# Router logits computed inside the first feed-forward stage instead of in rounds of their own

## The chip, the cores and the metric

One program on one core of a Trainium2 chip. The metric is the time of one execution on the device in microseconds (us). The core has a matmul engine (PE, TensorE), a vector engine (DVE), an activation engine (ACT, ScalarE), a general engine (POOL, GpSimd) and a queue engine that only issues transfers (SP). Each runs its own instruction list and waits for the others on semaphores.

## The reference, cut to what matters

8192 tokens of width 128 (32 sequences of 256) go through two layers, all in float32.

```python
xn = layernorm(x)
x = x + attention0(xn) + fp4_ffn(xn)      # first layer
xn = layernorm(x)
logits = xn @ wg.T + bg                   # 8 experts, router of the second layer
vals, idx = top_k(logits, 2)              # then softmax over the two
x = x + attention1(xn) + sum over e of weight[:, e] * expert_e(xn)
```

attention1 multiplies its scores by `exp(-|distance_decay| * |i - j|)`. The two layernorms of the second layer are without gain and offset. So a logit is `rstd * (x . (wg - mean(wg))) + bg`: the router's weights can be centred once, and the mean of x then drops out.

## The kernel before, in words

x stays in on-chip memory as 64 tiles of 128 tokens (NT = 64) or 32 batches of 256 (NB = 32). The stages follow one another, each a block at whose end all engines meet:

1. Loads and the first attention (two blocks, lines 248 to 605). SP issues w_lr, att_sb, then the chunks of xT and x. PE waits for the first two (line 355), takes the column means of w_lr (line 357), DVE subtracts them (line 304), and then PE projects xT (line 342).
2. The first feed-forward layer (the block up to line 914), batch by batch in a software pipeline. For batch b: DVE quantizes the normed tokens, POOL finishes, PE transposes them into X_BANK (`turn_x`, L858), ACT copies them (`copy_xqT`, L808), PE multiplies (`gate_up`, L867), ACT takes the silu (L814), DVE forms the hidden rows (L686) and quantizes them (L627 to L634), POOL finishes (L639, L641), PE transposes (`turn_h`, L878), ACT copies (L821, L822), PE projects down (`down`, L890), and DVE adds the result to x (`add_ffn`, L718) and takes its statistics (L722). One step of the loop holds work of four batches; two steps make a body, and there are 16 bodies. PE runs in each step `gate_up(b+1)`, `turn_h(b-1)`, `turn_x(b+3)`, `down(b-1)`. `pairs` writes the first body and the last two out and loops over the others. After the last batch `ln_finish` (L120 to L130) turns the statistics into mean and rstd, with ACT's square root (L135) between.
3. Routing (one block, lines 970 to 1162). First eight rounds over four batches each: DVE norms the tokens (`norms`, L221), PE transposes them (L1032), ACT copies the transposed rows (L1015) and puts the normed rows into y (L1016), PE multiplies with wgt (L1039), and DVE adds bgb (`logits`, L1068). PE waits ahead of the first round for eight transfers, the last of them wgt, bgb and dd (line 1025). Then one chain on DVE: integer tables made by POOL are turned to floats, and the distances are scaled (L1087 to L1094); the two best experts of each token (L1098 to L1110); the gates (L1112 to L1118); PE counts with `tri` and `ones` (L1044, L1045); a running sum over tiles (L1123 to L1128); the slots (L1130 to L1137); padding rows and the table of expert tiles (L1139 to L1162).
4. The second attention over all 32 batches, PE's list written out slot by slot, with the expert tiles beside it in 23 of them, and the sums to the output. It starts when all of stage 3 is done; POOL starts with scattering the rows (L1841).

Of the kernel before, what the change touches and what calls it, by code (L numbers as in the profile page):

```python
# [12 lines left out]
P = 128  # L13
# [27 lines left out]
def build(nc, h, h_t, w_lr_t, att, wf_t, ln_gamma, ln_beta, w_gate_up, w_down, w_qkv_t, qk_bias, v_bias,  # L41
# [14 lines left out]
    with ctx:  # L56
# [188 lines left out]
        with nc.Block() as block:  # L245
            @block.sync
            def _(sp):
# [11 lines left out]
                sp.dma_start(att_sb[:, :], att).then_inc(lr_loaded, 16)  # L259
                load_xT(0)  # L260
# [75 lines left out]
            def _(pe):  # L336
# [18 lines left out]
                pe.wait_ge(lr_loaded, 32)  # L355
                pe.wait_ge(consts_ready, 1)
                pe.matmul(bank[6][:, 0:2 * D], part_of[:, :], w_lr[:, :], start=True, stop=True).then_inc(wm_ready, 1)
# [247 lines left out]
        xqT, hqT = ring("f_xqT", S), ring("f_hqT", 2 * DC * P)  # L605
# [5 lines left out]
        D_BANK, X_BANK = bank[6], bank[7]  # L611

# [47 lines left out]
        with nc.Block() as block:  # L660
# [124 lines left out]
            def _(act):  # L785
# [18 lines left out]
                def copy_xqT(b, j):  # L804
                    act.wait_ge(xqT_full, b + 1)
                    if at_least(b, 2):
                        act.wait_ge(gu_ready, b - 1)
                    act.activation(xqT[j][:, :], X_BANK[:, 0:S], ACT.Copy).then_inc(xqT_copied, 1)  # L808
# [16 lines left out]
                def step(b, j):  # L825
# [4 lines left out]
                    if at_most(b, NB - 4):  # L830
                        copy_xqT(b + 3, 1 - j)
# [16 lines left out]
                copy_hqT(NB - 1, 1)  # L848
                ln_sqrt(act, var_ready, std_ready, 3)

            @block.tensor
            def _(pe):
                def turn_x(b, p, j):
                    pe.wait_ge(fx_quant, p + 1)
                    if at_least(b, 1):
                        pe.wait_ge(xqT_copied, b)
                    for k in range(2):
                        mm = pe.transpose(X_BANK[:, k * P:(k + 1) * P], xq[:, j * S + k * D:j * S + (k + 1) * D], ident[:, :])  # L858
                    mm.then_inc(xqT_full, 1)
# [22 lines left out]
                def down(b, j):  # L882
# [9 lines left out]
                    mm.then_inc(ffn_ready, 1)  # L892

                def step(b, p, j):
# [4 lines left out]
                    if at_most(b, NB - 4):  # L899
                        turn_x(b + 3, p + 1 + j, 1 - j)  # L900
                    if at_least(b, 1):
                        down(b - 1, 1 - j)
# [29 lines left out]
        xnR = [sbr(f"xnR{j}", [P, S]) for j in range(RU)]  # L932
# [1001 lines left out]
```

## Time and profile before

| | us |
|---|---|
| median of 3 runs | 1706.35 (1706.29 to 1714.68) |
| the profiled execution, its own time | 1712.89 |
| its span, first to last instruction | 1711.1 |
| loads and first attention | 0 to about 150 |
| first feed-forward stage, with its tail | about 150 to 489.6 |
| routing | 490.1 to 573.7 |
| second attention and experts | 574.2 to 1711.1 |

The profile is of one execution. Its busy times are per engine, and an idle stretch is put down to what ended it. The granted clock of PE is a share of its full 2.4 GHz: 0.50 is 1.2 GHz.

### The profile page before, as it was taken

Reading aid. Unit: us, or ns where it says so; the run is one execution under the profiler, and the core shown is the slowest. Engines: PE = TensorE matmul, PEld = TensorE weight load, DVE = VectorE, ACT = ScalarE, POOL = GpSimd, SP = SyncE. Lnnn points to the kernel's source line nnn. Section 1 sums busy time; section 2 is a strip of 40 time slices with the busy share of each in tenths; the row PEclk is TensorE's granted clock in tenths of the full one; section 3 lists DMA queues with packets and bytes.
Section 4 is the critical chain, followed back from the end, with each engine's and each line's share of the span. In section 5 each row is a group of like instructions: output and inputs, shape, how many; then the busy total and the mean of one; then the engine's idle time right before and its main releaser. Section 6 shows DMA issues by size and latency. Waiting matters only on the chain.

```text
span 1711.1 us, 40996 instructions
## 1 busy us (share of the span) xinstructions
PE 1403.1 (82%) x10969; PEld 1137.6 (66%) x10970; DVE 1237.0 (72%) x4038; ACT 720.6 (42%) x1408; POOL 888.9 (52%) x1235
## 2 busy tenths in 40 slices
PE   8893565666656178889999999999999999999976
PEld 5681344444456055558888888888888888888854
DVE  5547999999956667776777676777667677766767
ACT  2211333334223178884444444444444444444445
POOL 0001666666620476753565565566556556555645
PEclk9667888778855589989999999999999999999998
DMA  6000000000030254556555666556556656656676
GB/s 217 1 0 0 1 0 0 0 0 0 1 84 0 47 107 95 96 94 147 135 146 134 128 138 144 135 135 144 133 128 139 140 137 137 143 133 129 135 176 209
DMA packets 145859, 165.44 MB, mean 97 GB/s; under 512 B 16304, under 2 KB 95984, under 8 KB 145680
## 3 DMA queue, kind: packets, MB, share of 16 engines
q1 hardware_dynamic: 137040, 146.72, 38.0%
q0 software_dynamic: 8768, 18.11, 4.0%
q8 instruction: 23, 0.38, 0.1%
q14 instruction: 28, 0.23, 0.1%
HBM read 128.83 MB, written 35.94 MB: 96 GB/s over the span
## 4 chain that ended last, share of the span: by engine, by line
PE 41%; DVE 12%; issue 7%; ACT 2%; DMA 2%; DVEq 1%; POOL 1%; SPq 1%; POOLq 0%; ACTq 0%
PE bank L1463 13%; PE bank L1485 8%; PE bank L1495 7%; DVE sc L1767 5%; PE bank L1470 5%; PE bank L1527 4%; PE bank L1446 1%; PE bank L1442 1%; DVE yx L1724 1%; ACT pt L1591 1%; DVE hh L1685 1%; DVE at L1707 1%; POOL sc L1822 1%; ACT sc L1597 1%; DVE rmx L1767 1%
## 5 line engine op out<-in xcount | busy, mean ns | idle before, releaser
L1767 DVE CUSTOM_DVE_ANT_0 sc<-bank,decay 128x256 f32<-128x256 f32 x1024 | 388.4, 420 | 304.0 <-PE bank L1527 302.7
L1822 POOL TENSOR_SCALAR sc<-sc,rmx 128x256 f32<-128x256 f32 x768 | 385.2, 512 | 379.2 <-DVE rmx L1767 375.6
L1591 ACT ACTIVATE pt<-bank 128x512 f32<-128x512 f32 x512 | 304.7, 595 | 197.3 <-PE bank L1485 181.1
L1485 PE MATMUL bank<-ident,sc 128*128 128x128 f32 x2048 | 329.5, 280 | 20.9 <-POOL sc L1822 16.5
L1463 PE MATMUL bank<-yx,wst 128*128 128x128 f32 x2208 | 277.0, 279 | 31.5 <-DVE yx L1724 28.7
L1463 PEld LDWEIGHTS bank<-yx,wst 128*128 128x128 f32 x2208 | 257.1, 192 | 58.7 <-DVE yx L1723 43.6
L1485 PEld LDWEIGHTS bank<-ident,sc 128*128 128x128 f32 x2048 | 237.9, 142 | 62.9 <-issue 20.4
L1527 PE MATMUL bank<-kst,qst 96*128 96x256 bf16 x1024 | 200.5, 277 | 32.4 <-DMA kst<-qk_parts 17.0
L1586 ACT ACTIVATE hh<-bank 128x512 f32<-128x512 f32 x138 | 82.5, 598 | 246.4 <-PE bank L1463 246.4
L867 PE MATMUL bank<-wgu,f_xqT 128*128 128x352 f32 x256 | 114.5, 606 | 85.9 <-DVE f_hq L686 85.4
L1837 POOL DMA_INDIRECT moe_slot_rows<-yx,xr x138 | 149.3, 1082 | 28.1 <-issue 24.6
L1841 POOL DMA_INDIRECT moe_x_rows<-y,slot x128 | 124.8, 975 | 41.8 <-issue 41.5
L1470 PE MATMUL bank<-wdm,hh 128*128 x1104 | 145.8, 275 | 0.0
L867 PEld LDWEIGHTS bank<-wgu,f_xqT 128*128 128x128 f32 x256 | 61.4, 252 | 122.9 <-issue 110.1
L1527 PEld LDWEIGHTS bank<-kst,qst 96*128 96x128 bf16 x1024 | 95.0, 100 | 67.2 <-DVE rmx L1767 26.6
L1495 PE MATMUL bank<-pt,va 128*32 128x256 f32 x2048 | 130.7, 398 | 7.7 <-ACT nT L1571 5.0
L1470 PEld LDWEIGHTS bank<-wdm,hh 128*128 128x128 f32 x1104 | 134.1, 192 | 0.0
L1597 ACT ACTIVATE sc<-sc,rmx 128x256 f32<-128x256 f32 x200 | 95.2, 505 | 43.0 <-DVE rmx L1767 41.7
L814 ACT ACTIVATE f_sg<-bank 128x704 f32<-128x704 f32 x32 | 24.3, 758 | 192.7 <-PE bank L867 192.7
L1495 PEld LDWEIGHTS bank<-pt,va 128*32 128x32 f32 x2048 | 62.5, 114 | 57.1 <-issue 16.4
L1687 DVE SCALAR_TENSOR_TENSOR hh<-hh,bank 128x512 f32<-128x512 f32 x138 | 94.8, 687 | 4.8
L639 POOL TENSOR_TENSOR f_x<-f_x 128x512 f32<-128x512 f32 x16 | 27.2, 1701 | 132.5 <-DVE f_x L634 132.5
(273 smaller groups left out, 2201.9 us busy)
## 6 DMA issues: line engine op xcount, KB each, us to landing
wst<-in_w_gate_t_dram SPq DMA_DIRECT2D x141, 256.0 KB, 2.9
wst<-in_w_up_t_dram SPq DMA_DIRECT2D x141, 256.0 KB, 3.8
qk_parts<-qkp SPq DMA_DIRECT2D x32, 384.0 KB, 2.4
qst<-qk_parts SPq DMA_DIRECT2D x192, 64.0 KB
kst<-qk_parts SPq DMA_DIRECT2D x192, 64.0 KB
xr<-moe_x_rows SPq DMA_DIRECT2D x144, 65.0 KB, 2.8
xT<-in_h_t_dram SPq DMA_DIRECT2D x8, 512.0 KB, 8.5
y<-moe_slot_rows SPq DMA_DIRECT2D x8, 512.0 KB, 16.2
```

Source lines behind the costliest of these rows:

```text
L867: mm = pe.matmul(bank[2 * g + k][:, 0:FI], xqT[j][:, k * P:(k + 1) * P], wgu[:, g * FI:(g + 1) * FI], start=True, stop=True)
L1463: mm = pe.matmul(b[:, c * P:(c + 1) * P], wst[i % NW][:, o:o + P], yx[(i - 2) % NY][:, D:2 * D], start=True, stop=True)
L1470: mm = pe.matmul(G_BANK[:, 0:D], hh[i % 2][:, c * P:(c + 1) * P], wdm[:, bass.ds(col + c * D, D)], start=(c == 0), stop=(c == HC - 1))
L1485: mm = pe.transpose(T_BANK[u % 2][:, c * S + i * P:c * S + (i + 1) * P], sc[u % 4][:, i * S + c * P:i * S + (c + 1) * P], ident[:, :])
L1495: mm = pe.matmul(misc[i * VW:(i + 1) * VW, a * S:(a + 1) * S], va[j][:, (c * H1 + u) * VW:(c * H1 + u + 1) * VW], pt[PT[u]][:, c * S:(c + ...
L1527: mm = pe.matmul(S_BANK[s % 2][:, i * S:(i + 1) * S], qst[j][:, s * S + i * P:s * S + (i + 1) * P], kst[j][:, s * S:(s + 1) * S], start=Tr ...
L1591: act.activation(pt[PT[u]][:, :], T_BANK[u % 2][:, :], ACT.Exp, scale=-1.0).then_inc(exped, 1)
L1597: act.activation(sc[s % 4][:, i * S:(i + 1) * S], sc[s % 4][:, i * S:(i + 1) * S], ACT.Identity, scale=-1.0, bias=rmx[:, q:q + 1]).then_in ...
L1767: ins = dve.tensor_tensor_reduce(sc[s % 4][:, i * S:(i + 1) * S], S_BANK[s % 2][:, i * S:(i + 1) * S], decay[:, i * S:(i + 1) * S], 1.0, - ...
L1822: pool.tensor_scalar(sc[s % 4][:, i * S:(i + 1) * S], sc[s % 4][:, i * S:(i + 1) * S], -1.0, rmx[:, q:q + 1], ALU.mult, ALU.add).then_inc( ...
L1837: pool.indirect_dma_start(slot_rows[:, :], bass.IndirectOffsetOnAxis(ap=xr[j][i][:, D:D + 1].bitcast(U32), axis=0), yx[i % NY][:, 0:D], No ...
L1841: pool.indirect_dma_start(x_rows[:, :], bass.IndirectOffsetOnAxis(ap=slot[:, t:t + 1], axis=0), y[:, t * RW:(t + 1) * RW], None).then_inc( ...
```

## The change

Announced in words as: the table of expert tiles and the padding rows are computed behind the opening of the second attention, in two halves, instead of at the end of the routing. The diff has no edit of the kind; L1139 to L1162 stand as they stood, in the same block. What the diff has:

- The loads of wgt, bgb and dd move from the routing block to the head of the first block, between att_sb and the first chunk of xT. PE's first wait takes all five (80 in place of 32). wgt is centred as w_lr is: one more matmul on PE, one more subtraction on DVE.
- In the feed-forward stage `turn_x(b)` also transposes, from b = 5 on, the unnormed rows of x of batch b - 5 (`turn_raw`) into the second half of X_BANK, and goes on up to b = 34, the last three with raw rows alone. `copy_xqT` copies 512 columns where it copied 256. `down` is followed by two matmuls of the raw rows with wgt, 8 columns each (`logits`); their results stay in free columns of D_BANK and of the two H banks. Where `down` is of an odd batch, its semaphore is given after them. PE's bodies are all written out. At the end two more pairs of raw transposes, one copy on ACT and four matmuls.
- The eight rounds of the routing are gone. ACT makes y's normed rows straight from x, one instruction for each of the 64 tiles: 32 ahead of the gates' exponential, 32 behind that of the decay. DVE multiplies the raw logits by rstd (four instructions) and adds bgb (one).
- The distances are scaled behind the gap of the two best logits (GAP_AT), no longer ahead of the logits.
- tri holds 0 and -1 in place of 1 and 0, and ebase goes into the running sum at its head, so two instructions over 512 columns (lines 1131 and 1133) are dropped and one over 8 is added.

```diff
+                for dst, src in ((wgt[:, :], wg_t), (bgb[:, :], bg.broadcast_to((P, NE))),
+                                 (dd[:, :], distance_decay.broadcast_to((P, 1)))):
+                    sp.dma_start(dst, src).then_inc(lr_loaded, 16)
                 load_xT(0)
...
+                dve.tensor_tensor(wgt[:, :], wgt[:, :], bank[6][:, 2 * D:2 * D + NE], ALU.subtract)
...
-                pe.wait_ge(lr_loaded, 32)
+                pe.wait_ge(lr_loaded, 80)
...
+                pe.matmul(bank[6][:, 2 * D:2 * D + NE], part_of[:, :], wgt[:, :], start=True, stop=True).then_inc(wm_ready, 1)
...
-                    act.activation(xqT[j][:, :], X_BANK[:, 0:S], ACT.Copy).then_inc(xqT_copied, 1)
+                    lo, hi = 0 if at_most(b, NB - 1) else S, 2 * S if at_least(b, RAW) else S
+                    act.activation(xqT[j][:, lo:hi], X_BANK[:, lo:hi], ACT.Copy).then_inc(xqT_copied, 1)
...
+                act.wait_ge(xqT_full, NB + 4)
+                act.activation(xqT[1][:, :], X_BANK[:, :], ACT.Copy).then_inc(xqT_copied, 1)
                 ln_sqrt(act, var_ready, std_ready, 3)
...
+                def turn_raw(m, lo):
+                    pe.wait_ge(ffn_added, m + 1)
+                    for k in range(2):
+                        mm = pe.transpose(X_BANK[:, lo + k * P:lo + (k + 1) * P], x[:, bass.ds(m * S + k * D, D)], ident[:, :])
+                    return mm
...
+                    if at_least(b, RAW):
+                        mm = turn_raw(b - RAW, S)
+                    mm.then_inc(xqT_full, 1)
+
+                def logits(pm, jm, src):
+
                     for k in range(2):
+                        o = D_BANK[:, bass.ds(S + (pm * 2 + k) * NE, NE)] if jm == 0 else \
+                            bank[4 + k][:, bass.ds(LG_AT + pm * NE, NE)]
+                        mm = pe.matmul(o, src[:, k * P:(k + 1) * P], wgt[:, :], start=True, stop=True)
+                    return mm
...
+                    if pm is None:
+                        mm.then_inc(ffn_ready, 1)
+                        return
+                    if j == 0:
+                        mm.then_inc(ffn_ready, 1)
+                    pe.wait_ge(xqT_copied, b + RAW)
+                    mm = logits(pm, 1 - j, xqT[j][:, S:2 * S])
+                    if j == 1:
+                        mm.then_inc(ffn_ready, 1)
...
-                pairs(pe, body)
+                for i in range(NP):
+                    body(i)
                 turn_h(NB - 1, 1)
                 down(NB - 1, 1)
+                pe.wait_ge(xqT_copied, NB + 3)
+                turn_raw(NB - 2, 0)
+                turn_raw(NB - 1, S).then_inc(xqT_full, 1)
+                pe.wait_ge(xqT_copied, NB + 4)
+                for jm in range(2):
+                    logits(NP - 1, jm, xqT[1][:, jm * S:(jm + 1) * S])
...
-                pool.memset(tri[:, :], 1.0).then_inc(iotas, 1)
+                pool.memset(tri[:, :], 0.0).then_inc(iotas, 1)
...
-                with act.Fori(0, RDS) as it:
...
+                def rows(lo, hi):
+                    for t in range(lo, hi):
+                        act.activation(y_tiles[:, t, 0:D], x[:, t * D:(t + 1) * D], ACT.Identity, bias=mr3[:, t:t + 1],
+                                       scale=rstd[:, t:t + 1])
+
+                act.wait_ge(rt_c.sem, MR_AT)
+                rows(0, NT // 2)
+                act.wait_ge(rt_c.sem, GAP_AT)
+                act.activation(w2[:, :], m2[:, :], ACT.Exp).then_inc(gate_exp, 1)
                 act.wait_ge(rt_c.sem, DIST_AT)
                 act.activation(decay[:, :], dist[:, :], ACT.Exp, scale=-1.0).then_inc(dec_exp, 1)
+                rows(NT // 2, NT)
...
-                norms(0)
-                with dve.Fori(0, RDS - 1) as it:
-                    norms(it + 1)
-                    logits(it)
-                logits(RDS - 1)
...
+                then(dve.scalar_tensor_tensor(mr3[:, :], mean[:, :], -1.0, rstd[:, :], ALU.mult, ALU.mult))
...
+                then(*[dve.tensor_tensor(lg4[:, :, q, :], raw[q], rs4[:, :, q].unsqueeze(2).broadcast_to((P, NP, NE)), ALU.mult)
+                       for q in range(4)])
                 dve.wait_ge(iotas, 6)
...
+                then(dve.tensor_tensor(by_e(lg[:, :]), by_e(lg[:, :]), over_t(bgb[:, :]), ALU.add),
+                     dve.tensor_copy(rev[:, :], revi[:, :]))
...
                 then(dve.tensor_copy(cumA[:, :], bank[1][:, 0:NL]))
+                then(dve.tensor_tensor(cumA[:, 0:NE], cumA[:, 0:NE], ebase[:, :], ALU.add))
...
-                then(dve.tensor_copy(cnt[:, :], src[:, NL - NE:NL]))
-                then(dve.tensor_tensor(src[:, :], src[:, :], bank[1][:, 0:NL], ALU.subtract))
+                then(dve.tensor_tensor(cnt[:, :], src[:, NL - NE:NL], ebase[:, :], ALU.subtract))
                 then(dve.tensor_tensor(src[:, :], src[:, :], bank[0][:, 0:NL], ALU.add))
-                then(dve.tensor_tensor(by_e(src[:, :]), by_e(src[:, :]), over_t(ebase[:, :]), ALU.add))
```

Left out here: the removed bodies of the rounds on ACT, PE and DVE, the moved lines of the distances, and the counts of SP's waits, which follow the moved loads.

## Rows read from the trace of the kernel before

**Rows 1.** The page: busy time of each engine.
```profile
PE 1403.1 (82%) x10969; PEld 1137.6 (66%) x10970; DVE 1237.0 (72%) x4038; ACT 720.6 (42%) x1408; POOL 888.9 (52%) x1235
```

**Rows 2.** Windows: stretch, length, busy (x instructions) per engine, clock, DMA, GB/s.
```profile
3.00:130.00 127.00, 117.71 (x521) 89.46 (x521) 68.25 (x160) 28.45 (x36) 5.70 (x3) 0.74 0.23 72
...
187.00:487.00 300.00, 188.80 (x865) 133.04 (x864) 272.28 (x429) 101.71 (x235) 191.70 (x134) 0.81 0.00 0
...
490.00:539.00 49.00, 40.27 (x192) 40.18 (x192) 25.04 (x98) 20.68 (x65) 4.56 (x13) 0.50 0.27 73
539.00:574.00 35.00, 3.75 (x4) 1.17 (x4) 30.93 (x75) 0.89 (x2) 0.00 (x0) 0.50 0.00 0
```

**Rows 3.** Timeline into the routing: start, length, engine, line, operation [idle before it].
```profile
489.02 0.55 DVE L130 RECIPROCAL rstd<-ln_b 128x64 f32<-128x64 f32 x1 [0.41 <-ACT ln_b L135]
...
494.39 0.20 POOL L1003 MEMSET tri<- 128x128 f32 x1
...
498.52 1.96 PE L1032 MATMUL bank<-ident,xnR_in 128*128 128x128 f32 x8 [12.18 <-DMA dd<-in_distance_decay_dram]
```

**Rows 4.** Timeline: one round of the logits and the head of the next.
```profile
505.20 2.33 DVE L221 TENSOR_SCALAR xnR_in<-x,mean,rstd 128x128 f32 x8 [1.17 <-ACT y L1016]
505.29 3.42 PE L1039 MATMUL bank<-wgt,xnR 128*128 128x8 f32 x16
...
510.22 2.33 DVE L221 TENSOR_SCALAR xnR_in<-x,mean,rstd 128x128 f32 x8 [1.17 <-ACT y L1016]
```

**Rows 5.** Timeline: the chain on DVE from the last logits to the table.
```profile
538.92 0.16 DVE L1087 CAST rev<-revi 128x8 f32<-128x8 int32 x1
...
541.11 0.69 DVE L1098 TENSOR_REDUCE m<-rt 128x64 f32<-128x512 f32 x1
...
549.79 0.22 DVE L1112 TENSOR_TENSOR m<-m 128x64 f32<-128x64 f32 x1
...
553.76 0.69 DVE L1123 COPY rt<-bank 128x512 f32<-128x512 f32 x1 [1.71 <-PE bank L1045]
...
564.73 0.17 DVE L1139 TENSOR_TENSOR padrow<-cnt,ebase 128x8 f32<-128x8 f32 x1
...
573.30 0.38 DVE L1162 CAST table<-tt 128x144 int32<-128x144 f32 x2
```

**Rows 6.** Timeline: ACT's table load in the routing, and four of its norms.
```profile
309.18 1.64 ACT L800 ACTIVATE f_ly<-y,f_mr,rstd 128x128 f32 x4
...
536.77 1.28 ACT L1019 ACT_TABLE_LOAD   x1
```

**Rows 7.** Timeline of the first microseconds: SP's issue, PE's first matmuls.
```profile
1.25 0.42 SPq L259 DMA_DIRECT2D att_sb<-in_att_dram  x1
...
3.09 1.22 PE L357 MATMUL bank<-w_lr,part_of 128*128 128x256 f32 x2 [3.09 <-DMA att_sb<-in_att_dram]
```

**Rows 8.** DMA issues: KB each, median us from issue to landing.
```profile
moe_x_rows<-spare SPq DMA_DIRECT2D x1, 1040.0 KB, 13.7
...
dd<-in_distance_decay_dram SPq DMA_DIRECT2D x1, 0.5 KB, 5.0
```

**Rows 9.** Timeline: one step of the feed-forward loop.
```profile
306.61 0.60 ACT L821 ACTIVATE f_hqT<-bank 128x512 f32<-128x512 f32 x1 [0.46 <-PE bank L878]
...
307.37 0.38 ACT L808 ACTIVATE f_xqT<-bank 128x256 f32<-128x256 f32 x1
307.53 1.41 PEld L890 LDWEIGHTS bank<-wdn,f_hqT 128*128 128x128 f32 x12 [1.05 <-ACT f_hqT L822]
...
309.30 0.42 DVE L718 TENSOR_TENSOR x<-x,bank 128x256 f32 x1 [1.05 <-PE bank L890]
```

**Rows 10.** Waits, 150 to 485: us in total, times, longest.
```profile
DVE x L718 <- PE bank L890: 8.0, 9, 2.0
```

**Rows 11.** Timeline: the tail of the feed-forward stage.
```profile
483.38 1.28 ACT L135 ACT_TABLE_LOAD   x1
...
486.38 0.42 DVE L718 TENSOR_TENSOR x<-x,bank 128x256 f32<-128x256 f32 x1 [5.74 <-PE bank L890]
```

More of the change, by code:

```diff
@@ L353, in scores @@
                     mm.then_inc(scored, 1)
-                pe.wait_ge(lr_loaded, 32)
+                pe.wait_ge(lr_loaded, 80)
                 pe.wait_ge(consts_ready, 1)
-                pe.matmul(bank[6][:, 0:2 * D], part_of[:, :], w_lr[:, :], start=True, stop=True).then_inc(wm_ready, 1)
+                pe.matmul(bank[6][:, 0:2 * D], part_of[:, :], w_lr[:, :], start=True, stop=True)
+                pe.matmul(bank[6][:, 2 * D:2 * D + NE], part_of[:, :], wgt[:, :], start=True, stop=True).then_inc(wm_ready, 1)
                 pe.wait_ge(wc_ready, 1)
@@ L611, in build @@
         D_BANK, X_BANK = bank[6], bank[7]
+        RAW = 5
+        LG_AT = DC * P
+        assert NP * 2 * NE <= BANK - S and NP * NE <= BANK - LG_AT
         fx_norm, fx_added, fx_sub, fx_quant = sem("f_x_norm"), sem("f_x_added"), sem("f_x_sub"), sem("f_x_quant")
@@ L880, in turn_h, with down @@
                     mm.then_inc(hqT_full, 1)
-                def down(b, j):
+                def down(b, j, pm=None):
                     pe.wait_ge(hqT_copied, b + 1)
@@ L898, in step @@
                         turn_h(b - 1, 1 - j)
-                    if at_most(b, NB - 4):
-                        turn_x(b + 3, p + 1 + j, 1 - j)
+                    turn_x(b + 3, p + 1 + j, 1 - j)
                     if at_least(b, 1):
-                        down(b - 1, 1 - j)
+                        down(b - 1, 1 - j, p - 1 if at_least(b, 2) else None)
                 def body(i):
@@ L930, in sbr @@
             return rt.enter_context(nc.sbuf_tensor(name, shape, dt))
-        xnR = [sbr(f"xnR{j}", [P, S]) for j in range(RU)]
-        xnR_in = [sbr(f"xnR_in{j}", [P, S]) for j in range(RU)]
+        mr3 = sbr("mr3", [P, NT])
         tri = sbr("tri", [P, P])
@@ L974, in _ @@
                 for dst, src in ((wqkv[:, :], w_qkv_t), (wo[:, :], w_out_t), (qkb[:, :], qk_bias),
[L975 to L977 removed]
+                                 (vb[:, :], v_bias.broadcast_to((P, D))), (ob[:, :], out_bias.broadcast_to((P, D)))):
                     sp.dma_start(dst, src).then_inc(w1_loaded[0], 16)
@@ L1002, in _ @@
                     .then_inc(spare_made, 1)
-                pool.memset(tri[:, :], 1.0).then_inc(iotas, 1)
+                pool.memset(tri[:, :], 0.0).then_inc(iotas, 1)
                 pool.wait_ge(iotas, 6)
-                pool.affine_select(out=tri[:, :], in_=tri[:, :], compare_op=ALU.is_gt, fill=0.0, base=0,
+                pool.affine_select(out=tri[:, :], in_=tri[:, :], compare_op=ALU.is_gt, fill=-1.0, base=0,
                                    pattern=[[1, P]], channel_multiplier=-1).then_inc(tri_ready, 1)
@@ L1113, in _ @@
                 assert c.n == GAP_AT
+                then(dve.tensor_copy(part[:, :], part_i[:, :]), dve.tensor_copy(tno[:, :], tno_i[:, :]),
+                     dve.tensor_copy(ebase[:, :], ebase_i[:, :]), dve.tensor_copy(dist[:, :], dist_i[:, :]))
+                then(dve.tensor_scalar(ebase[:, :], ebase[:, :], float(RG), None, ALU.mult),
+                     dve.scalar_tensor_tensor(dist[:, :], dist[:, :], -1.0, dist[:, :], ALU.mult, ALU.max),
+                     dve.scalar_tensor_tensor(dd[:, :], dd[:, :], -1.0, dd[:, :], ALU.mult, ALU.max))
+                then(dve.tensor_scalar(dist[:, :], dist[:, :], dd[:, 0:1], None, ALU.mult))
                 dve.wait_ge(gate_exp, 1)
+                assert c.n == DIST_AT, c.n
                 then(dve.tensor_scalar(w1[:, :], w2[:, :], 1.0, None, ALU.add))
```

82 lines of the change are left out of this document (16 added, 66 removed).

## The prediction

> **What bounds the kernel now.** I read the page first: PE is busy for 82% of the span and DVE for 72% [rows 1]. That says nothing of the stages the change touches, so the windows come next. In the feed-forward stage DVE is the full engine: 272 of 300 us, PE 189 [rows 2]. The routing has two parts. In 490 to 539 PE is the busiest, 40.3 of 49 us at a granted clock of 0.50 (1.2 GHz); in 539 to 574 DVE has 30.9 of 35 us and PE next to nothing [rows 2]. The timeline shows why. The first round waits for small loads: mean and rstd are ready at 489.57, and PE begins at 498.52, when dd has landed [rows 3]. Then a round takes 5.02 us (DVE's norms start at 505.20 and again at 510.22), and PE's 3.42 us of logits [rows 4] and some 1.96 us of transposes [rows 3] fill it. The last logit is in at 538.9, and from there DVE's chain runs alone to 573.68 [rows 5]. Nothing of the second attention starts before that, so what goes from the routing goes from the end.
>
> **Routing, the part that is removed.** The next thing that stays is the reduction for the best expert, at 541.11 [rows 5]. When does it start now? The block opens about 0.6 us later (tail, below). DVE needs one small instruction for mr3 (0.22, as L1112 for 64 columns, [rows 5]) and four over 128 columns; I take 0.3 us each, between the 0.22 of 64 columns and the 0.69 of 512 [rows 5]. That would end near 492.4. But it then waits for POOL's six marks, and the last is the memset of tri, which ended at 494.59 [rows 3]; with the shift 495.2. This wait was covered by the rounds and is bare now, some 2.8 us. Adding bgb over 512 columns costs 0.72 (13 instructions from 541.11 to 549.79 take 8.68 with the first 12 of 512 columns, so 0.72 each, [rows 5]), the cast of rev 0.16 beside it. The reduction starts at 496.1: **-45.0 us**.
>
> The moved casts and distances took 2.19 us (538.92 to 541.11). They now lie behind the gap, where DVE stood idle 1.71 us for PE's counts [rows 5]: **+0.5**. Two instructions over 512 columns go and one over 8 comes (0.2): **-1.2**.
>
> ACT makes y's rows beside this. Four norms with scale and bias take 1.64 us [rows 6], so 32 take 13.1. From about 491.3 they end at 504.4, then the table load of 1.28 [rows 6] ends at 505.7. The gap is marked at 496.1 + 8.9 = 505.0, and DVE, with its 2.2 us of casts, asks for the exponential at 507.2: hidden by 1.5 us. If a norm into y's wider rows took a fifth more, which no row shows, 1.1 us would show, and that end I keep. The other 32 rows end near 521; DVE ends at 573.68 - 45.7 = 528.0, so they cost nothing. SP's loads for the attention are now covered by a block of 37 us instead of 84: seven issues of some 0.47 us, and the last of the large ones takes 13.7 us [rows 8], so 20 us are left.
>
> **Tail of the feed-forward stage.** The last addition to x ends at 486.80 [rows 11]. Now PE turns its two raw tiles (0.24 each at this clock, eight in 1.96, [rows 3]) to about 487.5, and ACT copies 512 columns in 0.60 [rows 9], to 488.1. Before, the table of the square root was loaded at 483.38, long before it was needed [rows 11]; a copy now stands ahead, so the load runs 488.1 to 489.4 and the square root follows at once, to 489.8, where rstd's reciprocal had started at 489.02 [rows 3]. That is +0.7; PE's last four logits (0.43 each, eight in 3.42, [rows 4]) end at 489.9, about with it. I count **+0.6**, already in the -45.0. If the load goes ahead of the copy, it is 0.
>
> The Trainium skill (ScalarE: Activation LUTs, What ACT_TABLE_LOAD costs) states about 1.38 us of drain on top of the 1.28 of the load for each switch; the trace's load has the 1.28 and a next instruction of its own at once or much later. By the skill's page the sum would be a gain of 39.1 us, by the row it is 40.5.
>
> **Start of the kernel.** Three small loads stand ahead of PE's first matmul and of xT. SP's issue takes 0.42 us [rows 7] and some 0.05 to the next, 0.47 apiece: dd is issued at 1.25 + 3 x 0.47 = 2.66 [rows 7]. It lands 1.84 us later if it does as att_sb (1.25 to 3.09), and 5.0 us later if as dd did in the routing [rows 7, 8]. So PE starts at 4.5 or 7.7, not 3.09. One more matmul (0.43) and one more subtraction (about 0.2) follow before xT can be projected; with those +2.0 or +5.2. I take **+5.2**, since it is the row of the same transfer, also with a large one behind it, and keep +2.0 as the end. From there on PE is busy 117.7 of 127 us [rows 2], so the delay stays.
>
> **The feed-forward loop.** A batch gets two transposes, two matmuls of 8 columns on PE and 256 more columns to copy on ACT: at the lower clock 2 x 0.24 + 2 x 0.43 [rows 3, 4] and 0.60 - 0.38 = 0.22 us [rows 9], 1.56 us. None of it is DVE's, which is the full engine. Where could it reach DVE? In one step of each body DVE waits 1.05 us for `down`, and `down` waits for ACT's copy of the hidden rows [rows 9]. The raw transposes stand just ahead of that `down`, in the gap of 1.05 us in which PE waits for ACT [rows 9]; the wider copy stands behind the copy that `down` needs; the two logits come behind the mark that DVE waits for. In the other step the mark comes behind the logits, but DVE waited at only 9 of the stage's additions [rows 10]. The queue behind the new waits of PE (on x of batch b - 5, on ACT's raw copy) is `down` and the next `gate_up`; both were satisfied long before. I count **0**. Below: the clock (rival 3), above: rival 2. Writing the bodies out adds instructions to fetch, which the other written-out stretches show no wait for: 0.
>
> **Sum.** -45.0 + 0.5 - 1.2 + 5.2 = -40.5 us. The profiled execution took 1712.9 by its own time (span 1711.1), 6.5 above the median of 1706.35; against it that is 1672.4, and against the median **1665.9**.
>
> **Rivals.**
> 1. *The forecast*: the rounds go, the loop hides its new work. 0.70.
> 2. *The loop pays in part*: in the step where DVE waits, transposes and wider copy (0.48 + 0.22) land on the path: 16 x 0.7 = 11.2 us, 1677.1. For it: DVE does wait there. Against: the gap of PE covers them. 0.12.
> 3. *The clock gives back*: DVE waited 6.0 us inside the loop for `down` (8.0 less the 2.0 near the tail, [rows 10]), because `gate_up` runs at either clock. More work on PE could hold the upper level: 1659.9. 0.08. The Trainium skill (TensorE: Matmul & The Clock Gate, Loop structure matters more than you think) says that matmuls stay warm where the loop keeps them dense; the new matmuls go that way.
> 4. *Slower*: if PE, not DVE, sets the loop, because each batch's chain through PE and ACT closes a circle, the whole 1.56 us falls on each of 32 batches: +50, so 1715.8, 0.55% above. The point is 1.27 us per batch, above which the gain is used up. For it: the 1.05 us wait. Against: PE has 111 us free in 300 [rows 2]. 0.03.
> 5. *Not as announced*: the edit named in words (table and padding rows, from 564.73 to 573.68, 9 us, [rows 5]) is all that is there: 1697.4. Or it comes on top: about 1657. The diff speaks against both: 0.02 and 0.03.
> The remaining 0.02 is for what I have not seen, as likely slower as not.
>
> **The range.** The forecast's own ends are +2.0 at the start, the shorter tail, and ACT's 1.1 us: 1662 to 1667. Rivals 2 and 3 and a table moved as well give 1656 to 1677, and a little for the spread of runs makes **1655 to 1679**. About 0.5% (8.5 us) is what a measurement of this kernel can tell from no change. All cases but rivals 4 and the lone table are faster by more: faster 0.94, same 0.03, slower 0.03.
>
> **What would show it.** Right: the block of the routing opens near 495 on the old clock plus the start's delay, DVE idles 2 to 3 us for the memset of tri, the reduction follows 6 us behind the opening, and the routing lasts 37 us instead of 84. The first matmul starts at 7 to 8 us with dd as its releaser. The square root's table load stands behind the copy. DVE's wait for `down` in the loop stays near 6 us and the stage's length within 2 us. Wrong: the feed-forward stage longer by over 10 us, with DVE or ACT waiting for the new transposes or for the copy; a gate exponential that DVE waits for over 1 us; a stretch of the second attention that is slower than before.

## The result: slower by 1.2%, where 2.4% faster was forecast

The changed kernel takes 1726.34 us in the median of 5 runs (1722.81 to 1733.02), the kernel before 1706.35 us. The ratio is 1.0117, with a 95% interval of 1.0078 to 1.0156. The forecast was 1665.9 us, range 1655 to 1679. It missed by 60 us, on the other side of no change.

Both profiled executions agree with that: spans of 1731.0 us after and 1711.1 before, so +19.9 us. The timeline divides this in two. The last instruction of the routing chain (the cast of the table) starts at 533.82, where it started at 573.30 [rows 5]: 39.5 us earlier, against 40.5 forecast. The second attention then gives back 59.4 us.

**Up to the end of the routing.** The timeline of the changed kernel, all engines, only the lines that answer to rows shown before:

```profile
7.01 1.22 PE L361 MATMUL bank<-w_lr,part_of 128*128 128x256 f32 x2 [7.01 <-DMA dd<-in_distance_decay_dram]
...
9.04 3.72 PE L346 MATMUL bank<-xT,wc 128*128 128x512 f32 x4 [0.59 <-DVE wc L308]
...
493.02 0.42 DVE L726 TENSOR_TENSOR x<-x,bank 128x256 f32<-128x256 f32 x1 [5.74 <-PE bank L918]
...
494.74 1.28 ACT L135 ACT_TABLE_LOAD   x1
496.03 0.35 ACT L135 ACTIVATE ln_b<-ln_a,eps 128x64 f32<-128x64 f32 x1
496.41 0.55 DVE L130 RECIPROCAL rstd<-ln_b 128x64 f32<-128x64 f32 x1 [1.16 <-ACT ln_b L135]
...
501.88 0.69 DVE L1093 TENSOR_TENSOR rt<-rt,bgb 128x512 f32<-128x512 f32 x1 [3.23 <-POOL tri L1040]
...
502.78 0.69 DVE L1096 TENSOR_REDUCE m<-rt 128x64 f32<-128x512 f32 x1
...
515.53 0.69 DVE L1128 COPY rt<-bank 128x512 f32<-128x512 f32 x1
...
533.82 0.38 DVE L1166 CAST table<-tt 128x144 int32<-128x144 f32 x2
```

Read it against the rows of before. PE's first matmul waits for dd and starts at 7.01, not 3.09 [rows 7]. The projection of xT, which had started at 5.52, starts at 9.04. Here is its line of the kernel before, with a wait for xT that the forecast did not count:

```profile
5.52 5.57 PE L342 MATMUL bank<-xT,wc 128*128 128x512 f32 x8 [1.21 <-DMA xT<-in_h_t_dram]
```

The last addition to x comes 6.64 us later than before [rows 11]. The table of the square root is loaded behind the copy, and rstd's reciprocal follows 3.39 us after the addition instead of 2.64. DVE waits 3.23 us for the memset of tri, as the forecast had named it (2.8). The reduction for the best expert starts 9.76 us behind that last addition; before it was 54.73 [rows 5, 11]. The difference, -44.97, is the forecast's -45.0. The copy of PE's counts has no wait ahead of it now.

**The second attention.** Its lines are unchanged by the diff, yet it is longer. SP's issue of qk_parts comes once in each batch and serves as a clock. The timeline of SP, the kernel before and then the changed one, in the stretch where each batch carries expert tiles:

```profile
1008.01 0.33 SPq L1339 DMA_DIRECT2D qk_parts<-qkp  x1
...
1045.48 0.33 SPq L1339 DMA_DIRECT2D qk_parts<-qkp  x1
...
1082.94 0.33 SPq L1339 DMA_DIRECT2D qk_parts<-qkp  x1
```

```profile
987.38 0.33 SPq L1343 DMA_DIRECT2D qk_parts<-qkp  x1
...
1028.20 0.33 SPq L1343 DMA_DIRECT2D qk_parts<-qkp  x1
...
1067.13 0.33 SPq L1343 DMA_DIRECT2D qk_parts<-qkp  x1
```

A batch took 37.5 us; now one takes 40.8 and the next 38.9. The list has two batches in a turn of its loop, and eleven turns, so the loop goes back to its head ten times. The ten pairs of intervals with such a return took 749.2 us before and 799.5 now: 74.9 and 80.0 us for a pair. The other intervals with expert tiles, two ahead of the first return and the last one, are unchanged, at 37.0, 37.5 and 35.8 us. The first turn, entered from straight code, still takes 75 us (784.0 to 858.9). So the cost belongs to the return. The loop of expert batches accounts for 50 us, and the batches without experts (free batches below) for another 8.5 (the first eight intervals sum to 206.9 us, before to 198.4).

What do the engines do at the return? The timeline of DVE across the loop's back branch, then the waits of DVE, then of PE, in 1000 to 1375 (us in total, times, longest), all of the changed kernel:

```profile
1019.50 0.69 DVE L1696 TENSOR_TENSOR qk<-qk,qkp 128x512 f32<-128x512 f32 x1
1022.24 0.29 DVE L1727 COPY yx<-bank 128x128 f32<-128x128 f32 x1 [2.06 <-issue]
1024.35 0.35 DVE L1728 TENSOR_SCALAR yx<-bank,xr 128x128 f32<-128x128 f32 x1 [1.81 <-issue]
1024.72 0.42 DVE L1771 CUSTOM_DVE_ANT_0 sc<-bank,decay 128x256 f32<-128x256 f32 x1
```

```profile
DVE yx L1727 <- issue: 10.4, 5, 2.3
DVE yx L1728 <- issue: 9.5, 5, 2.0
```

```profile
PE bank L1531 <- DVE rmx L1771: 17.0, 5, 3.6
```

None of these three waits stands in the same stretch of before. "issue" means that DVE waited for nothing that the profile knows. The two instructions are the first in the loop's body that DVE's datapath runs (the third and the fourth of the list; the two ahead of them only compute in registers). PE, which fills this stretch, then waits for DVE, 3.4 us at each return (17.0 in 5).

The DMA section of the page has the missing piece: queues that nobody in the kernel issues to. The page of before, then of after (packets, MB, share; of after also the engines' busy line, for [rows 1]):

```profile
q8 instruction: 23, 0.38, 0.1%
q14 instruction: 28, 0.23, 0.1%
```

```profile
PE 1403.4 (81%) x10971; PEld 1128.8 (65%) x10972; DVE 1214.8 (70%) x3948; ACT 733.1 (42%) x1412; POOL 883.9 (51%) x1235
...
q14 instruction: 88, 0.72, 0.1%
q8 instruction: 30, 0.49, 0.1%
```

q14 carries 60 packets more, of 8 KB each (0.72 MB in 88). In the stretch 1000 to 1375 the DMA view of before has no line for it, and that of after this one:

```profile
q14 instruction: 24, 0.20, 0.2%
```

That is five packets in each turn of 80 us. So instructions are loaded anew in every turn after the first, which before stayed in place. 0.2 MB is nothing for the DMA engines; what counts is that DVE stands still until they are there.

What moved the code? Counted in the built programs, DVE's list has 53 instructions fewer ahead of the second attention (the rounds are gone), so its loops begin 53 instructions earlier in the list. The loop of expert batches has 328 instructions in both. PE's list, with its bodies written out, has 628 more, and is the obvious other suspect; ACT's has 47 more, POOL's one.

### The profile page after: what moved, and what is told of

Read it like the earlier page. It is cut to its first block, busy times and chain, and to the rows that moved or that the text cites. A ratio compares the mean times of both kernels' runs of the same rounds, so it can differ in the third digit from the quotient of the medians.

```text
span 1731.0 us, 40471 instructions
## 1 busy us (share of the span) xinstructions
PE 1403.4 (81%) x10971; PEld 1128.8 (65%) x10972; DVE 1214.8 (70%) x3948; ACT 733.1 (42%) x1412; POOL 883.9 (51%) x1235
## 3 DMA queue, kind: packets, MB, share of 16 engines
q1 hardware_dynamic: 137040, 146.72, 37.6%
## 4 chain that ended last, share of the span: by engine, by line
PE 42%; DVE 13%; issue 9%; ACT 2%; DMA 2%; DVEq 1%; SPq 1%; POOL 1%; POOLq 0%; ACTq 0%
PE bank L1467 13%; PE bank L1499 8%; PE bank L1489 8%; PE bank L1474 5%; DVE sc L1771 5%; PE bank L1531 4%; DVE yx L1728 1%; PE bank L1446 1%; PE bank L1450 1%; DVE at L1711 1%; DVE hh L1689 1%; ACT pt L1595 1%; DVE rmx L1771 1%; DMA wdm<-moe_slot_rows 1%; ACT sc L1601 1%
## 5 line engine op out<-in xcount | busy, mean ns | idle before, releaser
L1531 PE MATMUL bank<-kst,qst 96*128 96x256 bf16 x1024 | 202.7, 280 | 75.4 <-DVE rmx L1771 57.9
L1841 POOL DMA_INDIRECT moe_slot_rows<-yx,xr x138 | 145.3, 1053 | 28.4 <-issue 26.4
L1499 PE MATMUL bank<-pt,va 128*32 128x256 f32 x2048 | 146.2, 434 | 7.7 <-ACT nT L1575 5.0
L1499 PEld LDWEIGHTS bank<-pt,va 128*32 128x32 f32 x2048 | 67.0, 123 | 66.9 <-issue 31.4
```

Of the source, the lines that this page charges most:

```text
L1499: mm = pe.matmul(misc[i * VW:(i + 1) * VW, a * S:(a + 1) * S], va[j][:, (c * H1 + u) * VW:(c * H1 + u + 1) * VW], pt[PT[u]][:, c * S:(c + ...
L1531: mm = pe.matmul(S_BANK[s % 2][:, i * S:(i + 1) * S], qst[j][:, s * S + i * P:s * S + (i + 1) * P], kst[j][:, s * S:(s + 1) * S], start=Tr ...
L1841: pool.indirect_dma_start(slot_rows[:, :], bass.IndirectOffsetOnAxis(ap=xr[j][i][:, D:D + 1].bitcast(U32), axis=0), yx[i % NY][:, 0:D], No ...
```

## The experiments

The theory: what counts is where DVE's loop lies against the edges of the 8-KB blocks. A block holds 128 instructions, if one is 64 bytes. Setting the edges so that they agree with the times at which packets arrive in the profile, the loop of before touches three blocks and stays loaded; that of after touches four, and then each turn loads them anew. (In the built programs its head is the instruction 1146 of DVE's list before and 1093 after.) The rivals: PE's longer list, the earlier start of the attention, the raw logits' stage itself, or a later clock. The tool is an instruction that does nothing: an increment of a semaphore that nobody waits for, put n times at the very head of DVE's list. They are not free: each takes 0.09 us there. With 53 DVE still comes in time for the changed kernel's late first matmul (8.50 us, as without them); more of them delay the first projection, as said below.

```diff
             def _(dve):
+                for _ in range(53):
+                    dve.sem_inc(code_pad, 1)
                 dve.wait_ge(wm_ready, 1)
```

**53 of them in the changed kernel**, so that the loops stand again where they stood before.

> The changed kernel with 53 empty semaphore instructions at the head of DVE's list, where DVE waits for the first loads anyway; they put DVE's loops of the second attention at the same place, modulo a code block of 8 KB (128 instructions of 64 bytes), as in the kernel before. Theory A (DVE's loop bodies now lie over one code block more, and every turn loads five blocks anew while DVE stands still for two of them): the instruction packets in the loops vanish, a pair of batches takes 75.0 us instead of 79.8, and the kernel takes 1666 us (1661 to 1672). Theory B (PE's written-out list, or the placing of tiles in memory, slows the second attention): stays at 1726 us.

Measured: 1668.01 us (1665.03 to 1671.66), ratio to before 0.9748 (0.9704 to 0.9792). Fifty-three instructions that do nothing made the kernel 58 us faster by the medians (63 by the two ratios to before). From the first issue of qk_parts to the last it is 57.0 us, 1059.8 for 1116.8. SP's timeline has its 37.5 us back, and DVE's waits in 1000 to 1375 have one line left, without "issue":

```profile
998.66 0.33 SPq L1346 DMA_DIRECT2D qk_parts<-qkp  x1
...
1036.09 0.33 SPq L1346 DMA_DIRECT2D qk_parts<-qkp  x1
...
1073.54 0.33 SPq L1346 DMA_DIRECT2D qk_parts<-qkp  x1
```

```profile
DVE sc L1774 <- PE bank L1534: 107.6, 71, 3.1
```

**128 of them**, a whole block: the loop lies as in the changed kernel against the edges, but further down the list.

> The changed kernel with 128 empty semaphore instructions at the same place: exactly one code block, so every loop keeps its place within a block. Theory A: stays slow, 1726 us (1720 to 1734), five instruction packets of 8 KB in each turn as now. If it is the padding itself (a later start of DVE, a shift of some kind) that helps in the run with 53, this one is near 1666 too.

Measured: 1730.0 us, ratio 1.0126 (1.0072 to 1.0181), ten pairs of 799.8 us together. This rules out that the empty instructions help by themselves, or by a delay at the head. Such a delay is there: DVE's first subtraction starts at 13.13, not 8.49, and PE's first projection 4.6 us later than in the changed kernel.

**75 of them in the kernel before** (53 + 75 = 128, so this places the old loop where the changed kernel has it).

> The kernel before with 75 empty semaphore instructions at the head of DVE's list: 128 - 53, so DVE's loops lie within their blocks as in the changed kernel, with nothing else of the change. Theory A: slower than before by what the changed kernel's second attention lost, 1706 + 58 = 1764 us (1755 to 1772), with instruction packets in each turn. Theory B: 1706 us.

Measured: 1761.89 us, ratio 1.0292 (1.0249 to 1.0336). The kernel before, with nothing of the change, gets the same fault, so neither the earlier start nor the raw logits nor any longer list is needed for it. (3.2 us of its time are the 75 instructions themselves: the first projection starts at 8.69, not 5.52.) Ten pairs take 800.1 us, and DVE's waits in 1000 to 1375 (four turns lie in it) have the two lines:

```profile
DVE yx L1726 <- issue: 8.3, 4, 2.2
DVE sc L1770 <- issue: 8.3, 4, 2.2
```

In the changed kernel the second wait comes behind the third instruction of the body, at L1728. Here that instruction (L1727) still runs and the next on the datapath waits, so the edge is one instruction further on, though the count puts both at one place.

**PE's bodies written out in the kernel before.**

```diff
-                pairs(pe, body)
+                for i in range(NP):
+                    body(i)
```

> The kernel before with PE's feed-forward bodies written out as in the changed kernel, nothing else. Theory A: 1706 us (1700 to 1712), no instruction packets of 8 KB in the loops, some more of 16 KB in the feed-forward stage. Theory B, for PE's list: slower by up to 58 us, 1764.

Measured: 1708.57 us, ratio 0.9988 (0.9961 to 1.0016). The page shows that the longer list is loaded (q8 grows from 23 to 29 packets, q14 stays), and the time shows no cost of it. It has 521 instructions more here; the other 107 of the 628 are the change's own.

```profile
q8 instruction: 29, 0.48, 0.1%
q14 instruction: 28, 0.23, 0.1%
```

The forecast had priced this edit at 0, and was right in that; it had looked at the wrong engine's list.

**10 and 70 of them in the changed kernel**, to try the map of the blocks itself. With 10, the loop of expert batches should fit in three blocks, while that of the free batches still touches a fourth.

> The changed kernel with 10 empty semaphore instructions at the head of DVE's list. By theory A with the block edges worked out from the packets (a block edge 3 to 5 instructions behind the head of the loop of the expert batches in the changed kernel), 10 more put that loop (328 instructions) onto three blocks, and leave the loop of the six free batches (288 instructions) on four. So a pair of expert batches takes 75.0 us without packets, and the free batches keep theirs: 1668 us plus what the free batches lost, 6 us: 1674 (1670 to 1679). If any shift by a few instructions is of no use (only the exact place of before is good), it stays at 1726.

Measured: 1671.22 us, ratio 0.9808 (0.978 to 0.9836). A shift of ten instructions is enough. Expert pairs last 74.9 us; the free batches keep their packets, 13 in 600 to 745 as in the changed kernel, where 53 empty ones leave 4:

```profile
q14 instruction: 13, 0.11, 0.3%
```

This small rest is worth some 3 us by the medians, but it is not clear of the scatter: the first eight intervals sum to 202.7 us, and in the runs without these packets to 197.8 (with 108) up to 201.1 (before with 75).

> The changed kernel with 70 empty semaphore instructions. By theory A the loop of the free batches then lies on three blocks, and that of the expert batches (it starts at 0.98 of a block, with 70 of 128 more at 0.53, and is 2.56 blocks long) on four again: slow in the expert batches alone, 1668 + 11 x 4.9 = 1722 us (1716 to 1728), five packets in each of the 11 turns. If more padding is just better, or the place does not matter once it has changed, near 1668.

Measured: 1686.41 us, ratio 0.9867 (0.9847 to 0.9887). **This missed**, by 36 us. The loop did load five packets in every turn, as expected, but DVE had one wait in a turn, not two, and ten pairs took 763.6 us, not 800. "Four blocks" alone doesn't set the price. What differs is the edge: by the count it lies 61 instructions behind the loop's first one here, and 3 in the changed kernel. As I read it, DVE there gets the first block, runs a few instructions, and stands before the next block, which is not yet loaded; with 61 instructions to run, the next one is there in time.

**108 of them**, written down after that miss: the edge 23 instructions behind the head.

> The changed kernel with 108 empty instructions at the head of VectorE's list. By the counts of the built programs this puts the expert loop's first instruction some 23 ahead of an edge between two 8-KB blocks (after: 3 ahead; with 70 instructions: 60 ahead), the loop again over four blocks, and the free batches' loop on three. Where 70 instructions gave one wait per turn and 76.2 us per pair of batches, and after two waits and 79.8 us, theory B (refined): the second wait needs the edge within the few instructions that are at hand when the loop's head has been loaded; 23 instructions ahead it is loaded in time, so one wait, pairs of 76 to 76.5 us, 1684 us (1678 to 1690). Rival C: every edge in the first batch's opening gives a second wait, however far, and the 70 instructions hid it by some other work: pairs of 79 to 80 us, 1722 us (1716 to 1728). Rival D: the size of the wait goes with the distance, and lies between: 1692 to 1714 us. Packets of 8 KB on the instruction queue: five per turn of the expert loop in all three.

Theory B in it is the reading of the paragraph above. Measured: 1686.79 us, ratio 0.9869 (0.9832 to 0.9907), ten pairs 762.9 us, again five packets and one wait in a turn. (2.8 us of its time come from the start, where the 108 instructions hold the first projection up to 11.82.) The waits of DVE and PE in 1000 to 1375, two answers:

```profile
DVE yx L1730 <- issue: 10.3, 5, 2.1
```

```profile
PE bank L1534 <- DVE rmx L1774: 6.3, 5, 1.3
```

The start times of the packets in one turn bear the reading out. For each packet the table has its distance from the return and, in brackets, about how many instructions of the body DVE had begun by then:

| kernel | edges, by the count | 1st | 2nd | 3rd | 4th | 5th |
|---|---|---|---|---|---|---|
| changed | 3, 131, 259 | 1.0 (0) | 3.4 (3) | 6.7 (17) | 37.6 (132) | 69.4 (272) |
| changed + 108 | 23, 151, 279 | 1.0 (0) | 3.5 (7) | 7.0 (26) | 38.1 (156) | 69.0 (288) |
| changed + 70 | 61, 189, 317 | 1.0 (0) | 3.4 (7) | 18.7 (73) | 45.0 (192) | 75.8 (322) |

The first packet brings the head. The second comes 2.5 us behind it wherever the edge lies, and only a DVE that has come to the edge by then waits for it. The other three come 1 to 14 instructions behind an edge: each time DVE enters a block, the one behind it is loaded. So the fifth is the block behind the loop. This also says why three blocks stay and four don't, if four blocks are what is held: three and the one ahead fit, four and the one ahead don't. That last step is an inference from which packets come, and no run varies it by itself.

The size of the cost follows as well. With 108, PE waits 1.26 us for DVE at a return (6.3 in 5), and nine of the ten turns behind one take 76.0 to 76.3 us, for 74.9: about as much more. The rest of DVE's 2.1 us is made up, since DVE isn't full. The waits of the changed kernel cost PE 3.4 us, but its pair is 5.1 longer. The rest goes with the clock. The windows 1000 to 1375, of before, of the changed kernel and of the one with 108 (length, busy and instructions of PE, PEld, DVE, ACT, POOL, clock, DMA share, GB/s):

```profile
1000.00:1375.00 375.00, 359.12 (x3345) 315.90 (x3344) 263.60 (x1023) 160.34 (x282) 220.09 (x381) 1.00 0.61 137
```

```profile
1000.00:1375.00 375.00, 344.97 (x3130) 298.21 (x3129) 246.08 (x953) 149.26 (x262) 202.58 (x356) 0.97 0.59 129
```

```profile
1000.00:1375.00 375.00, 354.11 (x3299) 310.28 (x3298) 259.52 (x1008) 158.02 (x277) 214.74 (x376) 1.00 0.58 135
```

PE is the full engine here, 359 of 375 us at a granted clock of 1.00 (2.4 GHz). In the changed kernel it is granted 0.97 in the mean, and windows just behind three returns, then the long rest of one of these turns, show how that mean comes about:

```profile
1027.00:1029.00 2.00, 2.00 (x21) 0.96 (x24) 1.80 (x6) 0.60 (x1) 1.56 (x3) 0.50 0.04 14
1105.00:1111.00 6.00, 5.40 (x40) 2.43 (x41) 3.81 (x15) 0.84 (x2) 3.78 (x7) 0.50 0.24 90
1187.00:1190.00 3.00, 3.00 (x27) 1.29 (x30) 2.23 (x7) 0.60 (x1) 2.56 (x5) 0.50 0.19 68
...
1030.00:1104.00 74.00, 69.12 (x638) 61.62 (x630) 48.43 (x188) 31.37 (x55) 39.66 (x69) 1.00 0.60 129
```

Behind each wait of 3.4 us in this stretch the clock falls to 0.50 (1.2 GHz), for about 3 us at one return and about 7 at another, and is 1.00 for the rest of the turn. The turns in 940 to 1420 with the short fall last 79.1 to 79.7 us, those with the long one 80.5 to 80.7. In the kernel with 108, whose PE waits 1.3 us, one of the ten turns has such a fall, at 934, and it is the one that takes longer, 78.0 us:

```profile
934.00:937.00 3.00, 3.00 (x32) 1.18 (x24) 1.83 (x6) 0.47 (x1) 2.19 (x4) 0.50 0.50 188
```

So a fall costs 1 to 2 us, which is what was missing.

The kernels side by side. Blocks and edge are worked out from the count; the interval is from the first issue of qk_parts to the last, in the profiled execution, and is free of what the empty instructions cost at the start.

| kernel | blocks | edge behind the head | waits at a return | ten pairs | first to last issue | median |
|---|---|---|---|---|---|---|
| before | 3 | | 0 | 749.2 | 1058.0 | 1706.35 |
| changed | 4 | 3 | 2 | 799.5 | 1116.8 | 1726.34 |
| changed + 10 | 3 | | 0 | 749.0 | 1061.9 | 1671.22 |
| changed + 53 | 3 | | 0 | 748.8 | 1059.8 | 1668.01 |
| changed + 70 | 4 | 61 | 1 | 763.6 | 1073.1 | 1686.41 |
| changed + 108 | 4 | 23 | 1 | 762.9 | 1071.0 | 1686.79 |
| changed + 128 | 4 | 3 | 2 | 799.8 | 1116.9 | 1730.0 |
| before + 75 | 4 | 3 | 2 | 800.1 | 1111.7 | 1761.89 |

**The small loads moved back, and tri first.** With 53 empty instructions, wgt, bgb and dd are issued behind the first chunks of xT and x, with a semaphore of their own; wgt is centred at the end of the first block; POOL sets tri ahead of its tables.

```diff
-                for dst, src in ((wgt[:, :], wg_t), (bgb[:, :], bg.broadcast_to((P, NE))),
-                                 (dd[:, :], distance_decay.broadcast_to((P, 1)))):
-                    sp.dma_start(dst, src).then_inc(lr_loaded, 16)
                 load_xT(0)
                 load_x(0)
+                for dst, src in ((wgt[:, :], wg_t), (bgb[:, :], bg.broadcast_to((P, NE))),
+                                 (dd[:, :], distance_decay.broadcast_to((P, 1)))):
+                    sp.dma_start(dst, src).then_inc(wg_loaded, 16)
...
-                pe.wait_ge(lr_loaded, 80)
+                pe.wait_ge(lr_loaded, 32)
...
+                pool.memset(tri[:, :], 0.0).then_inc(iotas, 1)
...
-                pool.memset(tri[:, :], 0.0).then_inc(iotas, 1)
                 pool.wait_ge(iotas, 6)
```

> The changed kernel with DVE's loops at the place of before (53 empty instructions), and the two small costs of the change taken away: wgt, bgb and dd are loaded behind the first chunks of xT and x and centred at the end of the first block, and POOL sets tri to zero first in the routing block, not last. The first costs 3.5 us in the changed kernel's trace (the first projection starts at 9.04, not 5.5), the second 3.2 us of idle DVE. Expected: 1668.0 - 3.5 - 2.5 = 1662 us (1658 to 1666). If the delay at the start is made up later anyway, only 2.5 us: 1665.5.

Measured: 1661.81 us (1657.08 to 1669.29), ratio 0.9738 (0.9714 to 0.9761). The timeline of it, PE and DVE:

```profile
3.35 1.22 PE L366 MATMUL bank<-w_lr,part_of 128*128 128x256 f32 x2 [3.35 <-DMA att_sb<-in_att_dram]
...
486.65 0.69 DVE L1099 TENSOR_TENSOR rt<-rt,bgb 128x512 f32<-128x512 f32 x1
487.26 1.90 DVE L1100 CAST rev<-revi 128x8 f32<-128x8 int32 x1
489.19 0.69 DVE L1102 TENSOR_REDUCE m<-rt 128x64 f32<-128x512 f32 x1
```

PE starts 3.7 us earlier, and the wait for tri is gone. The projection behind it starts at 6.23, 2.8 us earlier and not 3.5, for here the 53 empty instructions do show: DVE's subtraction waits for them up to 5.75. Half of the wait for tri comes back as a cast of 8 columns that takes 1.90 us, where it took 0.26. It ends, at 489.16, with POOL's memset of 2080 columns (487.30 to 489.13), beside which it runs. So this second step is worth 1.5 us: 4.88 us from rstd's reciprocal (484.31) to the reduction, against 6.37 in the changed kernel. The two steps are read from the profile; beside the kernel with 53 alone, measured against other runs of before, the ratios don't separate them.

**The table moved as well**, as the words that announce the change have it, but in one piece: DVE computes padding rows and table in the opening of the second attention.

```diff
-                then(dve.tensor_tensor(padrow[:, :], cnt[:, :], ebase[:, :], ALU.add),
...
-                then(dve.tensor_copy(table[:, 0:TT], trow[:, :]), dve.tensor_copy(table[:, TT:2 * TT], tcol[:, :]))
...
+                then(dve.tensor_tensor(padrow[:, :], cnt[:, :], ebase[:, :], ALU.add),
...
+                dve.sem_inc(table_made, 1)
...
+                pool.wait_ge(table_made, 1)
```

> As e7, and the padding rows and the table of expert tiles are computed by DVE behind the opening of the second attention, where it stood idle 14.8 us for the first stacked rows (the edit that the words of the change name, in one piece), with POOL, SP and PE waiting for it where they first read it. The routing block ends 9 us earlier, and DVE's 9 us lie in the idle stretch: e7 - 9 = 1653 us (1649 to 1657). Against: if the opening is held up by DVE after all, or by the transfers of the routing block, e7 again, 1662.

Measured: 1656.6 us (1650.73 to 1666.18), ratio 0.9717 (0.969 to 0.9745), the fastest version here: 50 us below the kernel before, 70 below the changed one, 58 of them by the empty instructions. Its timeline on DVE:

```profile
526.71 0.16 DVE L1813 TENSOR_TENSOR padrow<-cnt,ebase 128x8 f32<-128x8 f32 x1
...
535.49 0.38 DVE L1836 CAST table<-tt 128x144 int32<-128x144 f32 x2
541.75 0.43 DVE L1755 CUSTOM_DVE_ANT_0 sc<-bank,decay 128x256 f32<-128x256 f32 x1 [5.88 <-PE bank L1514]
```

The 9 us of the table lie in a stretch in which DVE waits for PE anyway, and 5.88 us of that wait are still left. From rstd's reciprocal (482.76) to this first scores instruction are 59.0 us, against 66.2 in the version above (484.31 to 550.51): 7.2 of 9 us gained in the profile. The medians are 5.2 us apart, with runs that spread over 15, and their intervals overlap.

## Why the prediction was wrong, by its own steps

- **The step that failed** is the last sentence on the loop, "Writing the bodies out adds instructions to fetch, which the other written-out stretches show no wait for: 0", together with what the sum takes for granted, that the second attention only starts earlier and is unchanged. The cost of loading instructions was thought of, but only for the list that grew, and as something that a straight list pays once. The list that shrank was DVE's, and the cost fell on a loop that begins 250 us behind the end of the edited stages (784.0 for 534.2), in each of its turns but the first. The term was set to 0, and the second attention grew from 1058.0 to 1116.8 us between its first and last issue of qk_parts. The runs put 58 us of the time on where DVE's loops lie (1726.34 to 1668.01).
- **The rounds removed, -45.0**: -44.97 in the profile (54.73 to 9.76 us behind the last addition). The wait for tri was 3.23 us for 2.8; the four instructions on the logits took 0.88 together for 1.2. The close agreement of the whole is partly luck: the tail is 0.15 and the wait 0.4 above the forecast, the four instructions 0.3 below it.
- **Casts and distances +0.5, two instructions dropped -1.2**: from the reduction to the cast of the table are 31.04 us, before 32.19: -1.15, where -0.7 was forecast.
- **ACT's rows hidden**: yes. The 32 rows ahead of the exponential take 12.41 us for 13.1. The exponential starts at 511.72, and DVE uses it at 513.86.
- **Start +5.2**: PE's first matmul came 3.92 us later and the projection 3.5 (5.52 to 9.04). dd landed 4.35 us behind its issue at 2.66, for 5.0, and the 1.21 us in which PE had waited for xT were counted as work. The feed-forward stage begins 5.15 us later (161.64 for 156.49), about the forecast's 5.2, but not by its reason: where the other 1.6 us come from is open, and single executions differ by more than that in this stretch (below).
- **Tail +0.6**: 0.75. No time passes behind the table load: it ends at 496.02 and the square root starts at 496.03. The figure of the Trainium skill (ScalarE: Activation LUTs, What ACT_TABLE_LOAD costs), another 1.38 us, does not show in this trace.
- **The feed-forward loop, 0**: +1.5. From the first quantizing reduction to the last addition are 331.4 us (161.64 to 493.02), before 329.9 (156.49 to 486.38). DVE's waits at the additions stayed at 2.0 us at most. Rivals 2 to 4 are out: no 11 us, no 50, no gain from the clock.
- **Rival 5**: the words of the change were indeed not in the diff, and the edit they name is worth about what the rival took for it (7 of 9 us).
- **Without the failed step** the forecast stands: with DVE's loops back in their blocks the kernel takes 1668.01 us, for 1665.9. Some of this is luck, as the start's 5.2 was too much by its own reason and the loop's 0 too little.

The list of what would show it wrong had "a stretch of the second attention that is slower than before", and that is what came, but no rival had a mechanism for it, so 0.03 for slower was far too little. A term of a whole stage, 1137 of 1711 us, had been set to zero change because its source lines didn't change.

The profiled executions of the changed kernel and of the one with 53 empty instructions differ by 65.1 us, the medians by 58.3. Some 9 us of the 65.1 come ahead of the feed-forward stage, which begins at 161.64 in the one and 152.60 in the other, at a granted clock of 0.73 and 0.81 in 3 to 130. The kernel before was at 0.74 there in its profile, and with PE written out, which touches nothing in that stretch, at 0.81. So it goes with the execution; what decides it was not tried.

## What to carry to other kernels

Removing instructions moves every loop behind them on that engine. Ahead of a forecast, count the instructions of each loop and each list; by the map of blocks above, a loop of DVE of more than two blocks (256 instructions) can fall out of place by an edit far ahead of it. After a surprise in unchanged code, look at the instruction queues in the DMA section and for "issue" waits at the first instructions of a loop's body, and shift the list by some empty instructions: it is a one-line test, and here also the cure, worth more than the whole change. Look at what the empty instructions hold up, at 0.09 us each.

## What the runs showed of the hardware that was not expected

- DVE's instructions come in 8-KB packets on q14. A loop of 328 instructions (21 KB at 64 bytes each; what speaks for this size is that a shift by 128, 8 KB, left everything as it was: 799.8 us for 799.5) ran for ten returns without a packet in one place, and with five packets in each turn in a place 10 instructions earlier. The price of a return was 0, 1.2 to 1.4 or 5.0 us, as none, one or two waits of about 2 us arose. The Trainium skill (Advanced Engine Details and Errata, ISA Cache) says that an engine's instruction cache has 32 KB (TensorE's 128) in only two lines of 16 KB, 256 instructions each. The runs agree with 64 bytes for an instruction, and with 32 KB in all if the block ahead is counted (three blocks and one ahead stayed, four and one ahead did not). For the pieces the measurement decides: packets of 8 KB for DVE, of 16 KB on q8 (0.49 MB in 30).
- The count is good to a few instructions only. The free batches' loop (288 instructions) ends right on an edge by the count both in the kernel before with 75 and in the changed one with 128; the intervals show it hurt in the second (sum of the first eight 206.8 us) and hardly in the first (201.1). The waits agree with that: the edge lies one instruction further on in the first. What moves it is open.
- Three small loads ahead of the large ones cost the start 3.5 us, and a cast of 8 columns took 1.90 us beside POOL's memset of 2080 columns, for 0.26 without.
- A wait of 3.4 us on PE, once in 80 us, went with a granted clock of 0.50 for about 3 or 7 us behind it; of ten waits of 1.3 us one did.
- An empty semaphore instruction takes DVE 0.09 us.
